# Region products and the sums of the attention weights as half as many matmuls of twice the width

**Profile.** One profiled execution on the slowest core, in us unless ns is written; L12 is line 12 of the kernel. 1 busy time (PEld: TensorE's weight loads), 2 busy tenths in 40 slices (PEclk: granted clock), 3 DMA queues, 4 the chain that ended last, 5 costly groups with the idle time before them and its releaser, 6 DMA issues.

```text
span 1212.7 us, 50934 instructions
## 1 busy us (share of the span) xinstructions
PE 1127.4 (93%) x21342; PEld 837.4 (69%) x21342; DVE 930.5 (77%) x1669; ACT 640.7 (53%) x1051; POOL 199.9 (16%) x271
## 2 busy tenths in 40 slices
PE   6989998899799899979899999999999999999994
PEld 3767776777677677767667777777777777777762
DVE  4588888788788688864688788787878788787873
ACT  3465666566466456542545555555555555555550
POOL 1001111111011111111212221221222221221220
PEclk9799999899899899998999999999999999999997
DMA  2111111111111110000022222312222221312223
GB/s 85 49 37 40 42 42 29 39 37 38 40 37 37 41 38 23 24 23 11 10 55 46 63 54 51 70 39 67 44 62 44 61 56 49 70 40 65 44 65 78
DMA packets 189177, 55.93 MB, mean 46 GB/s; under 512 B 151172, under 2 KB 184214, under 8 KB 189078
## 3 DMA queue, kind: packets, MB, share of 16 engines
q1 hardware_dynamic: 184800, 53.06, 18.3%
q10 hardware_dynamic: 4280, 1.40, 0.5%
HBM read 35.95 MB, written 18.35 MB: 45 GB/s over the span
## 4 chain that ended last, share of the span: by engine, by line
PE 72%; DVE 15%; issue 7%; ACT 2%; DMA 2%; SPq 1%; DVEq 1%; ACTq 0%
PE psG L1103 13%; PE psA L500 10%; PE psA L1145 7%; PE psG L1125 5%; PE psE L1203 5%; PE psA L1164 5%; PE psA L1178 4%; PE psE L454 3%; DVE probs L736 3%; PE psA L488 3%; PE psA L440 3%; DVE stack L1430 3%; DVE stack L1425 3%; PE psE L475 2%; PE psG L396 2%
## 5 line engine op out<-in xcount | busy, mean ns | idle before, releaser
L1399 DVE TENSOR_REDUCE cm<-psG 128x4 f32<-128x1024 f32 (+1 forms) x192 | 234.9, 1224 | 117.0 <-PE psG L1125 116.9
L1261 ACT ACTIVATE probs<-psG 128x1024 f32<-128x1024 f32 x192 | 196.4, 1024 | 128.1 <-PE psG L1103 127.7
L1103 PE MATMUL psG<-stack 32*128 32x256 f32 (+1 forms) x2048 | 218.3, 341 | 7.1 <-DVE cm L1399 6.5
L1112 PE MATMUL psG<-stack 32*128 32x256 f32 (+1 forms) x2048 | 220.2, 342 | 1.7 <-DVE cm L1399 1.7
L1478 POOL TENSOR_SCALAR_AFFINE_SELECT probs<-probs 128x1024 f32<-128x1024 f32 x128 | 139.6, 1103 | 471.6 <-ACT probs L1261 471.5
L1103 PEld LDWEIGHTS psG<-stack 32*128 32x128 f32 x2048 | 149.8, 185 | 64.2 <-DVE cm L1399 27.6
L1112 PEld LDWEIGHTS psG<-stack 32*128 32x128 f32 x2048 | 149.9, 185 | 3.4 <-DVE cm L1399 1.9
L886 POOL TENSOR_TENSOR X<-X,probs 128x96 f32 (+5 forms) x128 | 55.0, 461 | 513.0 <-ACT probs L628 513.0
L500 PE MATMUL psA<-probs,xh 128*128 128x512 f32 x256 | 129.7, 633 | 2.1 <-ACT xh L661 1.4
L1164 PE MATMUL psA<-xh,wqk 128*128 128x256 f32 x512 | 121.5, 381 | 0.0
L1425 DVE RECIPROCAL stack<-stack 128x128 f32<-128x128 f32 x128 | 115.7, 929 | 4.0 <-DMA stack<-totals 4.0
(11 more groups left out here) (140 smaller groups left out, 1803.7 us busy)
## 6 DMA issues: line engine op xcount, KB each, us to landing
X<-in_xr SPq DMA_DIRECT2D x32, 256.0 KB, 3.7
probs<-inverses SPq DMA_DIRECT2D x32, 256.0 KB
stack<-scratch_heads SPq DMA_DIRECT2D x32, 256.0 KB
stack<-totals SPq DMA_DIRECT2D x64, 128.0 KB
out<-X SPq DMA_DIRECT2D x32, 256.0 KB, 3.0
scratch_heads<-stack SPq DMA_DIRECT2D x126, 64.0 KB
totals<-stack SPq DMA_DIRECT2D x126, 4.0 KB
inverses<-rd SPq DMA_DIRECT2D x32, 32.0 KB, 1.5
```

The lines of the kernel that those rows point to most:

```text
L1103: last = nc.tensor.matmul(G[:, to:to + b.size], km[i.k][own_rows(r), o, e, b.keys_of(o) * P:(b.keys_of(o) + 1) * P], qm[i.k][own_rows(r), ...
L1112: nc.tensor.matmul(G[:, to:to + b.size], qm[j.k][own_rows(r), o, e, b.queries_of(o) * P:(b.queries_of(o) + 1) * P], km[j.k][own_rows(r), o ...
L1261: nc.scalar.activation(weights[i.k][:, b.weights_at:b.weights_at + 1024], G[:, base:base + 1024], ACT.Exp).then_inc(exp_done, 1)
L1399: nc.vector.reduce_max(slots, scores, AX_X).then_inc(max_done, 1)
```

**Old kernel.**

| | before |
|---|---|
| time, median of 3 (lowest to highest) | 1212.93 us (1212.18 to 1214.43) |
| profiled execution: time, span | 1214.44 us, 1212.7 us |
| granted TensorE clock, mean | 0.969 |
| busy PE, PEld, DVE, ACT, POOL | 1127.4, 837.4, 930.5, 640.7, 199.9 us |
| records of PE | 21342 |
| chain that ended last, by engine | PE 72%, DVE 15%, issue 7%, ACT 2%, DMA 2% |

**Task.**

```python
qn = q / jnp.maximum(jnp.linalg.norm(q, axis=-1, keepdims=True), 1e-12)
kn = k / jnp.maximum(jnp.linalg.norm(k, axis=-1, keepdims=True), 1e-12)
logits = jnp.einsum('bhnd,bhmd->bhnm', qn, kn) * scale + 16.0 * jax.nn.sigmoid(bias)
lg = jnp.where(mask, -jnp.inf, lg)      # tokens of other regions of a window
scores = jax.nn.softmax(logits, axis=-1)
o = jnp.einsum('bhnm,bhmd->bhnd', scores, v)
```

**Patch.** Three products of layer 0 take tiles of 128 columns where they took two of 64. The region products (L404, L428) have a stationary operand of 32x128 in place of two of 32x64. The sums (L475) take two windows at once as moving operand, 128 columns, with four selectors in place of eight; so they fill psE in 128 columns, and rd, the reciprocal and the DRAM tensor of the inverses are [128, 128] in place of [128, 64]. Four preparing copies of selectors fall away.

```diff
-    rd = sb("rd", [P, WTOK])
+    rd = sb("rd", [P, P])
-    inverses = nc.dram_tensor("inverses", [2, P, WTOK], F32).ap()
+    inverses = nc.dram_tensor("inverses", [2, P, P], F32).ap()
-    MADE = 11
+    MADE = 7
...
-                by_head = inverses[i.k].rearrange("(g u n) q -> g u (n q)", u=2, n=8)[:, 0]
+                by_head = inverses[i.k].rearrange("(g u n) q -> g u (n q)", u=4, n=4)[:, 0]
...
                 for o in range(CT):
-                    for e in range(2):
-                        for r in range(QUADS):
-                            at = r * 512 + o * TOKENS
-                            last = nc.tensor.matmul(G[e * WTOK:(e + 1) * WTOK, at:at + TOKENS], pick[own_rows(r), 2 * o + e, :],
-                                                    ct[own_rows(r), :], start=False, stop=True,
-                                                    tile_position=(r * COL, e * WTOK), skip_group_check=True)
+                    for r in range(QUADS):
+                        at = r * 512 + o * TOKENS
+                        last = nc.tensor.matmul(G[:, at:at + TOKENS],
+                                                pick[own_rows(r), 2 * o:2 * o + 2, :].rearrange("p e k -> p (e k)"),
+                                                ct[own_rows(r), :], start=False, stop=True,
+                                                tile_position=(r * COL, 0), skip_group_check=True)
...
                 for t in range(TT):
-                    for ww in range(2):
-                        for r in range(QUADS):
-                            at = r * 512 + t * TOKENS
-                            last = nc.tensor.matmul(G[ww * WTOK:(ww + 1) * WTOK, at:at + TOKENS],
-                                                    region_queries[own_rows(r), win(2 * t + ww)], region_keys[own_rows(r), :, :],
-                                                    start=False, stop=True, tile_position=(r * COL, ww * WTOK),
-                                                    skip_group_check=True)
+                    for r in range(QUADS):
+                        at = r * 512 + t * TOKENS
+                        last = nc.tensor.matmul(G[:, at:at + TOKENS], region_queries[own_rows(r), t * P:(t + 1) * P],
+                                                region_keys[own_rows(r), :, :], start=False, stop=True,
+                                                tile_position=(r * COL, 0), skip_group_check=True)
...
-                for n in range(8):
+                for n in range(4):
                     for r in range(QUADS):
-                        last = nc.tensor.matmul(E[own_rows(r), 0:WTOK], sel[:, n, :], prob[i.k][:, r, n // WINDOWS, n % WINDOWS, :],
-                                                start=(n == 0), stop=(n == 7), tile_position=(0, r * COL), skip_group_check=True)
-                        if n == 7:
+                        pair = prob[i.k][:, r, n // 2, 2 * (n % 2):2 * (n % 2) + 2, :].rearrange("p w q -> p (w q)")
+                        last = nc.tensor.matmul(E[own_rows(r), 0:P], sel[:, n, :], pair, start=(n == 0), stop=(n == 3),
+                                                tile_position=(0, r * COL), skip_group_check=True)
+                        if n == 3:
                             last.then_inc(sums_done, 1)
...
-                for n in range(8):
-                    nc.vector.tensor_copy(sel[:, n, :].rearrange("p (e u n) -> p u e n", u=2, e=2)[:, :, :, n],
-                                          half_of[:, :].unsqueeze(1).to_broadcast([P, 2, 2])).then_inc(made, 1)
+                for n in range(4):
+                    nc.vector.tensor_copy(sel[:, n, :].rearrange("p (e u n) -> p u e n", u=4, e=2)[:, :, :, n],
+                                          half_of[:, :].unsqueeze(1).to_broadcast([P, 4, 2])).then_inc(made, 1)
...
-                nc.vector.reciprocal(rd[:, :], E[:, 0:WTOK]).then_inc(r_done, 1)
+                nc.vector.reciprocal(rd[:, :], E[:, 0:P]).then_inc(r_done, 1)
```

More of the change, by code:

```diff
@@ L400, in scores @@
                 for o in range(CT):
-                    for e in range(2):
-                        for r in range(QUADS):
-                            at = r * 512 + o * TOKENS
-                            last = nc.tensor.matmul(G[e * WTOK:(e + 1) * WTOK, at:at + TOKENS], pick[own_rows(r), 2 * o + e, :],
-                                                    ct[own_rows(r), :], start=False, stop=True,
-                                                    tile_position=(r * COL, e * WTOK), skip_group_check=True)
-                            if o == CT - 1 and e == 1:
-                                last.then_inc(s_ready, 1)
+                    for r in range(QUADS):
[4 more added lines that the diff above has]
+                                                tile_position=(r * COL, 0), skip_group_check=True)
+                        if o == CT - 1:
+                            last.then_inc(s_ready, 1)
             def bounds(i):
@@ L424, in bounds @@
                 for t in range(TT):
-                    for ww in range(2):
-                        for r in range(QUADS):
-                            at = r * 512 + t * TOKENS
-                            last = nc.tensor.matmul(G[ww * WTOK:(ww + 1) * WTOK, at:at + TOKENS],
-                                                    region_queries[own_rows(r), win(2 * t + ww)], region_keys[own_rows(r), :, :],
-                                                    start=False, stop=True, tile_position=(r * COL, ww * WTOK),
-                                                    skip_group_check=True)
-                            if t == TT - 1 and ww == 1:
-                                last.then_inc(max_ready, 1)
+                    for r in range(QUADS):
[3 more added lines that the diff above has]
+                                                tile_position=(r * COL, 0), skip_group_check=True)
+                        if t == TT - 1:
+                            last.then_inc(max_ready, 1)
             def project_v(i):
```

**Outcome.** The kernel now needs 1.8% less time.

| | before | after |
|---|---|---|
| time, median (lowest to highest) | 1213.12 us (1212.18 to 1214.43) | 1190.99 us (1190.39 to 1192.89) |
| ratio, 95% interval | 1 | 0.982 [0.9803, 0.9837] |
| span of the profiled execution | 1212.7 us | 1189.4 us |
| granted TensorE clock, mean | 0.969 | 0.978 |
| busy PE, DVE | 1127.4, 930.5 us | 1122.7, 939.8 us |

The change is worth 22 us, near three times the 8 us that were forecast. Yet TensorE's busy time fell by 4.7 us only. So the question is where 22 us came from.

A forecast was written before the change was run, and what follows sets the result against it. It took layer 0's chain of waits through TensorE's sums, ScalarE's square and VectorE's norms as the bound. 32 images at 0.2 to 0.35 us give 6 to 11 us, taken as 8: 1205.0 us, range 1199.0 to 1211.5.

The forecast's parts named there:

- Step 1: Layer 0: TensorE's sums of the weights, between weighing and next image's projections, stand on the path with 0.89 us.
- Step 2: Layer 0 sums on TensorE: 32 matmuls of 128 columns at 18 ns take about 0.6 us, 0.3 us less per image.
- the right sign: Whole kernel: forecast faster, chance 0.76, against 0.16 for within 0.2% and 0.08 for slower.
- Step 3: Layer 0 region products: half the number at double width, their 0.48 us for 15 records within 0.1 us of unchanged.
- Step 4: Layer 0, VectorE: reciprocal of 128 columns 0.37 us longer, norms' 0.59 us idle nearly used up, gain 0.2 not 0.3 us.
- A little more from fewer instructions: Layer 0 images whose chain runs through TensorE: keep the whole 0.3 us plus a little more, no size given.
- The rival: Layer 0 inverses, 0.37 us later with twice the bytes, become each image's last wait: 0.3 us lost each, about 1222 us; slower 0.08.

**Why the prediction was wrong.**

The measured time is 1190.99 us against a forecast of 1205.0 us, 1199.0 to 1211.5 us.

**The main cause of the measured gain is instruction fetch, which the forecast did not have.** In the kernel before, TensorE's loop over pairs of images in layer 0 was loaded again in three bursts: from 180 to 420 us of the span 24 transfers of 16 KB on the instruction queue, stops of TensorE of 1.2 to 2.6 us in the middle of rows of equal matmuls, and behind the long stops a granted clock of 0.61 to 0.63 in place of 1.00. After the change no transfer and no such stop is left in that stretch. Each burst cost about 7 us, the three 20.7 us of the 23.3 us between the two profiled spans. The narrower products had made the loop's body 1708 instructions long, the wide ones make it 1516. With no product changed and only the head of the old loop moved to the start of a block of 256 instructions, the kernel took 1192.88 us (0 transfers from 180 to 420 us); with the head at slot 96 of a block it took 1213.94 us (24 transfers). So the work was not what paid; the loop's place and length in memory did. The sum of the forecast had no term for it.

**Step 1: the sums of the weights, 0.89 us an image, stand on the path from the weighing over TensorE's projections to VectorE's norms.** Right as to where they stand: after the change they still come between the weighing and the projections, with 0.87 us in the chain of one image.

**Step 2: half as many sums matmuls of 128 columns at 18 ns each save 0.3 us per image.** This step failed. In the chain of waits the 32 records of 128 columns took 0.87 us and the 64 of 64 columns had taken 0.89 us: 27 ns a record against 14 ns (with the tail of the last one 1.06 and 1.08 us). The 18 ns were half of 36 ns, taken for a record of 256 columns from a row of 32 records in layer 1. It was that row that was misread. The timeline joins neighbouring records of one line and prints one shape; with the shapes kept apart, the same 32 records (before, L1145, 803.4 to 804.9 us) are 16 of 256 columns and 16 of 128:

```profile
L1145 PE MATMUL psA<-probs,va x32: 272/326/403, 803.5 to 804.7; 128*32 128x256 f32 x16, 128*32 128x128 f32 x16
```

They come eight at a time, and the eights start at 803.51 (256 columns), 803.97 (128), 804.19 (256) and 804.62 us (128): about 54 ns a record of 256 columns (0.43 us for the eight from 804.19 us) and 27 ns a record of 128 (0.22 us for the eight from 803.97 us). Also, the 0.38 us taken off as a tail was the length of a whole record of 256 columns, while the next product starts 1.44 us after the start of the row. So 14, 27 and 54 ns for 64, 128 and 256 columns: on these tiles the time goes with the columns, half of 54 ns is the 27 ns that was measured, and half as many records of twice the width gain nothing. So the mechanism of the forecast, a shorter path through TensorE in each image, gave 0.02 us per image (29.44 to 29.41 us per pair) and not 0.2 to 0.35 us. That the forecast had the right sign is luck.

**Step 3: the region products stay within 0.1 us of unchanged.** About right, at the costly end. From the start of the score product before them to the start of what follows them, the bound took 1.36 us before (426.40 to 427.76 us) and takes 1.46 us after (298.47 to 299.93 us); that is 0.10 us more for this one. The other, with the scores in front of it, took 1.74 us (260.79 to 262.53 us) and takes 1.85 us (264.93 to 266.78 us). These 0.2 us per image did not lengthen the image: TensorE reaches the weighing later and waits there less for VectorE. From 180 to 420 us that wait was 6.8 us in 16 pieces in the old kernel with its loop at slot 0 (no bursts) and is 3.9 us in 8 pieces after the change; with the wide sums alone it was 6.7 us, with the wide region products alone 3.9 us.

**Step 4: the reciprocal on VectorE takes 0.37 us longer, with the square 0.3 us earlier that nearly uses up the 0.59 us of idle time before the norms, and the gain falls from 0.3 to 0.2 us.** The size was about right, 0.40 us more (0.96 us against 0.56 us). The effect was not, and the 0.3 us and 0.37 us together, 0.67 us, would have more than used up 0.59 us. From the start of the reciprocal to the norms that wait for the square it is 4.28 us before and after (447.85 to 452.13, 290.58 to 294.86 us), and the idle time before those norms is 0.57 us where it was 0.59 us. The square on ScalarE, which sets the start of the norms, did not come earlier, as the sums were no shorter. In between VectorE had waited 0.16 us for TensorE's group product, a wait that is gone after the change, and the small operations up to the norms follow each other more closely; so the longer reciprocal went into slack.

**"A little more from fewer instructions".** The one clause that came near the cause, and with no size. What could have been read ahead of the result: the chain had 7% of "issue", though after the change it still has 6%, so the share alone tells little; the chain of waits of before shows where such pieces are long, 2.45 and 1.95 us on either side of a piece of the scores at 400 us; and the page counts 83 transfers of kind "instruction". The forecast gave these gaps no term. Asking at which places in the loop they come, and how often, would have shown three bursts of about 7 us, an estimated upper bound of 21 us beside the 8 us.

**The rival: the inverses of the sums leave later and as twice the bytes, and their trip through DRAM becomes the last wait of each image, about 1222 us.** It did not come about. With twice the bytes the write still lands in 1.5 us, as the pages of both kernels have it, and undisturbed pairs took no longer. The 2.67 us that the outputs had waited for the inverses, at 407 us, lie inside the third burst; from 180 to 420 us the kernel before has three such waits, 4.2 us in all, one in each burst, and neither the kernel after nor the old one with its loop at slot 0 has any.

The Trainium skill's page "Advanced Engine Details and Errata", section "ISA Cache", gives TensorE 128 KB of instruction memory in lines of 16 KB, which is 256 instructions. Transfers of 16 KB agree (0.39 MB in 24), and so does the order of size: a body that touches 7 such blocks ran with no transfer for 240 us. By that figure alone 8 blocks would fit too; a body that touches 8 was loaded again, so what the loop could use here was 7, and no run isolates why. The Trainium skill's page "Runtime: NRT & Kernel Launch", section "Instruction fetch mechanics", says that a taken branch to code outside the present window of two pages forces a fetch before execution goes on; here the loop's branch went back from the seventh block to the first with no fetch at all, and the measurement decides.

**What to carry to other kernels.**

Idle time put down to "issue" in the middle of a row of equal instructions, with transfers on the instruction queue in the same stretch, was here a cost of the program's length and place and not of its work. Where a profile shows the same, count the instructions of the loop and the blocks of 256 that they touch, and move the loop's head before any product is rewritten. Halving the number of matmuls by doubling their columns does not by itself shorten the row: take the time per record at the very width and tile shape, with the shapes of a joined row kept apart, and if no row has it, give the range from "no gain" on. And compare a steady stretch of both kernels before explaining a difference of the whole: 29.44 against 29.41 us per pair said in one line that the 22 us lay elsewhere. An equal pair does not say that nothing in it changed, though: 0.2 us more of region products per image went into a wait that was there.

**What was not expected of the hardware.**

- TensorE's loop ran without instruction transfers where it touched 7 blocks of 256 (the old loop with its head at slot 0, 1192.88 us; the new one with 248 unused slots in it and its head at slot 0, 1191.87 us; the old one with the wide region products and its head at slot 96, 1191.49 us). Where it touched 8 it was loaded again (the old loop with its head at slot 96, 1213.94 us; the new one with the same unused slots and its head at slot 96, 1257.74 us). No trace shows at which slot the head of the kernel before lies; its 83 transfers, 24 of them from 180 to 420 us, are as many as the old loop has with its head at slot 96.
- With 8 blocks the old loop was loaded again in every third pair of images (bursts 95 us apart, nine transfers in each), the new one with the unused slots in every pair (60 transfers from 180 to 420 us, about nine a pair). Why every third, and why the second differs, stays open.
- The first sums of layer 0 began at 70.12, 70.24 and 70.25 us in the three kernels that were loaded again in the loop (the kernel before, the old loop with its head at slot 96, the new one with unused slots and its head at slot 96) and at 66.36 to 67.39 us in the five that were not, with a granted clock from 15 to 36.5 us of 0.76 in those three and of 0.84 in those five. So some 3 us of the difference between the two placements lie ahead of the loop. This part of the program comes before the loop and was the same in the two placements of the old kernel; no run explains it.
- Rows of f32 matmuls on four 128x32 tiles took a time in step with their columns: 14 ns a record at 64 columns, 27 ns at 128 and 54 ns at 256.
- The stops cost clock: 3.56 us for 32 records that took 1.97 us elsewhere, behind stops of 2.0 and 2.5 us, at a granted clock of 0.61 to 0.63. The nine stops of the kernel before make 17.9 us, the three bursts cost 20.7 us.
